# Attention and gated feed-forward layer on 8 cores: where the last scores of a period stand around a change of query bank

### Which function is being tuned?

```python
def attn(x, Wq, Wk, Wv, Wo):
    Q, K, V = (proj(W) for W in (Wq, Wk, Wv))   # (B, 16, T, 64)
    O = causal_softmax(Q @ K.T / 8) @ V         # online softmax by blocks of 128
    return merge_heads(O) @ Wo.T

def ffn(x, w_gate, w_up, w_down):               # int weights, scaled by 1/127
    h = silu(x @ wg.T) * (x @ wu.T)
    return h @ wd.T

x = layernorm(x + attn(x, ...))
x = layernorm(x + ffn(x, ...))
```

### Which lines change?

There are two edits, both in the loop over periods. In a period whose `fresh` begins a new bank, the first value halves of all of `fresh` are issued together, and the last scores follow them. In a period whose `now` begins a new bank, the last scores are issued behind both pieces of filler, where they were between the two.

```diff
@@ -905,9 +905,8 @@
                 following(now[1:2])
                 if more and pieces_now > 1:
                     fill(1)
-                firsts(fresh[:1])
+                firsts(fresh)
                 following(now[2:])
-                firsts(fresh[1:])
             else:
                 seconds(begun[:2])
                 following(now[:1])
@@ -917,9 +916,15 @@
                 firsts(fresh[2:])
                 settle(tick[0])
                 more = fill(1)
-                following(now[1:][-1:])
+
+
+                bank_next = bool(now) and plan[now[0]]["first"]
+                if not bank_next:
+                    following(now[1:][-1:])
                 if more and pieces_now > 1:
                     fill(1)
+                if bank_next:
+                    following(now[1:][-1:])
             begun, fresh = fresh, now
```

### What does the profiler show before the change?

One profiled execution on the slowest core, in us unless ns is written; L12 is line 12 of the kernel. 1 busy time (PEld: TensorE's weight loads), 2 busy tenths in 40 slices (PEclk: granted clock), 3 DMA queues, 4 the chain that ended last, 5 costly groups with the idle time before them and its releaser, 6 DMA issues.

```text
span 1344.5 us, 26677 instructions; the slowest of 8 cores (1333.4 to 1344.5 us)
## 1 busy us (share of the span) xinstructions
PE 1258.3 (94%) x9968; PEld 684.6 (51%) x9968; DVE 474.7 (35%) x871; ACT 713.3 (53%) x792; POOL 99.9 (7%) x194
## 2 busy tenths in 40 slices
PE   4989999999999999999887988999999999999997
PEld 2645656656556566565443543444444444444443
DVE  1444344343443444434232666112222222132223
ACT  0058878888788788888797836112011311311123
POOL 2000000000000000000110000210011001101100
PEclk9999999999999999999997989999999999999999
DMA  9914323434243342334991010762055324513412
GB/s 154 166 23 52 54 49 57 57 57 57 41 64 53 53 64 41 49 43 64 183 179 39 10 71 10 263 214 79 29 146 155 110 72 150 168 50 117 152 62 109
DMA packets 39448, 119.85 MB, mean 89 GB/s; under 512 B 13344, under 2 KB 13344, under 8 KB 37152
## 3 DMA queue, kind: packets, MB, share of 16 engines
q0 software_dynamic: 24672, 100.68, 35.2%
q1 hardware_dynamic: 14656, 17.47, 4.4%
HBM read 145.13 MB, written 27.39 MB: 128 GB/s over the span
## 4 chain that ended last, share of the span: by engine, by line
PE 83%; DMA 6%; ACT 4%; DVE 3%; issue 3%; POOL 0%; DVEq 0%; ACTq 0%; SPq 0%; POOLq 0%
PE pp L352 18%; PE ops L675 15%; PE dps L1120 12%; PE gps L1060 12%; PE ups L1066 12%; PE sps L625 8%; ACT pt L633 3%; DMA xb<-xP 3%; PE dps L964 3%; DMA lb<-linvd 2%; DMA linvd<-rcol 1%; DVE kbuf L368 1%; PE pp L311 1%; PE pp L272 1%; DVE ofm L716 0%
## 5 line engine op out<-in xcount | busy, mean ns | idle before, releaser
L633 ACT ACTIVATE pt<-sps,cbias 128x1024 bf16<-128x1024 f32 x544 | 578.7, 1115 | 113.5 <-PE sps L625 105.8
L675 PE MATMUL ops<-pt,vbuf 64*65 64x512 bf16 (+3 forms) x2560 | 337.7, 347 | 12.6 <-DVE rcol L700 6.9
L1072 ACT ACTIVATE sgb<-gps 128x512 bf16<-128x512 f32 x96 | 57.3, 597 | 369.0 <-PE gps L1060 369.0
L625 PE MATMUL sps<-qbuf,kbuf 64*128 64x512 bf16 (+3 forms) x1280 | 224.0, 349 | 12.2 <-ACT pt L633 11.4
L352 PE MATMUL pp<-xb,wkq 64*128 64x512 bf16 x1344 | 191.0, 378 | 19.1 <-DVE kbuf L368 14.3
L675 PEld LDWEIGHTS ops<-pt,vbuf 64*65 64x65 bf16 x2560 | 157.1, 108 | 98.3 <-issue 33.2
L1060 PE MATMUL gps<-x1T,wgu 128*128 128x512 bf16 x768 | 182.9, 381 | 2.8 <-ACT sgb L1072 2.8
L1066 PE MATMUL ups<-x1T,wgu 128*128 128x512 bf16 x768 | 181.7, 379 | 0.0
L1120 PE MATMUL dps<-wd,hbuf 128*128 128x512 bf16 x768 | 166.4, 379 | 0.0
L1075 DVE SCALAR_TENSOR_TENSOR hbuf<-ups,sgb 128x512 bf16<-128x512 f32 x96 | 66.4, 692 | 264.6 <-PE ups L1066 260.2
L1060 PEld LDWEIGHTS gps<-x1T,wgu 128*128 128x128 bf16 x768 | 75.3, 98 | 94.1 <-issue 4.6
(11 more groups left out here) (71 smaller groups left out, 624.1 us busy)
## 6 DMA issues: line engine op xcount, KB each, us to landing
wgu<-wgub POOLq DMA_DIRECT2D x96, 512.0 KB, 3.9
wgub<-wguP POOLq DMA_DIRECT2D x24, 512.0 KB, 7.1
xb<-xP POOLq DMA_DIRECT2D x8, 1024.0 KB, 36.8
lb<-linvd SPq DMA_DIRECT2D x32, 256.0 KB, 3.8
x<-xtok POOLq DMA_DIRECT2D x16, 512.0 KB, 10.6
yout<-x SPq DMA_DIRECT2D x15, 512.0 KB, 2.6
wdb<-wdP POOLq DMA_DIRECT2D x12, 512.0 KB, 7.3
wd<-wdb POOLq DMA_DIRECT2D x6, 1024.0 KB, 7.1
```

Of the source, the lines that this page charges most:

```text
L625: mm = pe.matmul(buf[:, h * 512 + so:h * 512 + so + w], kt[r, kb * 128:kb * 128 + 128], qt[r, g * 512 + q0:g * 512 + q0 + w], start=True, ...
L633: exp_at[j] = s_act.inc(act.activation(pt[j % NPT][:, :], buf[:, :], AF.Exp, bias=cbias[p % 2][:, 0:1]))
L675: mm = pe.matmul(ops[:, h * 512 + q0:h * 512 + q0 + w], vt[r, c0:c0 + 65], pt[j % NPT][r, h * 512 + so:h * 512 + so + w], start=(s["first" ...
L1072: gps_free[0] = s_act.inc(act.activation(sgb[j][:, :], gps[:, :], AF.Silu, scale=QS))
```

### What were the times without the change?

| what | value |
|---|---|
| time, median of 3 runs | 1341.56 us (1340.66 to 1342.15) |
| the profiled execution's own time | 1345.58 us |
| span of its slowest core (core 3) | 1344.5 us; the eight cores 1333.4 to 1344.5 us |
| PE matmul busy | 1258.3 us, 94% |
| ACT busy | 713.3 us, 53% |
| DVE busy | 474.7 us, 35% |
| mean granted TensorE clock, by core | 0.986 to 0.991 |
| exp on ACT (L633) | 544 of them, mean 1115 ns |
| share of the chain that ended last | PE 83%, DMA 6%, ACT 4%, DVE 3%, issue 3% |

### What was expected?

The prediction took TensorE (PE) to bound the attention, with some slack on ACT. It summed 8 us of drain plus 3.5 for the buffer less 3.5 for ACT to some 8 us: 1333.5 us, between 1328 and 1341.

### Did it help?

New time over old: 0.9967, so close to no change.

The kernel with the change takes 1338.19 us (median; the kernel before 1342.21 us beside it). The ratio is 0.9967, with a 95% interval of 0.9958 to 0.9975: faster by 4.4 us by the ratio, by 4.0 us by the two medians. The forecast was 8 us.

A forecast was written before the change was run, and what follows sets the result against it.

The forecast's parts named there:

- PE bounds the attention: In the attention, TensorE holds 83% of the chain of waits, so what counts is its idle time removed at bank changes.
- The term for the buffer: First filler behind a bank change: emptying its PSUM buffer starts 0.2 us earlier; some 20 changes give 3 to 4 us.
- The term for the drain: At a new bank's next period head, PE's 0.33 us wait for its value matmuls is mostly covered: 24 times, 8 us.
- The price for ACT: Behind bank changes, later scores delay their exps; ACT lags 0.1 to 0.2 us at two scores, costing 3 to 4 us.
- The way to a slower time: Later scores starve ACT at all 31 bank changes by 0.5 us more than is won back: 1345 us; slower 0.07.

### Why was the prediction right in direction and twice too large?

The main cause of the gain of 4.4 us (0.33%) is that the pair of last scores, moved behind both pieces of filler, gives DVE 0.2 us more to empty the projections' PSUM buffer, for which the first filler behind the bank change waits. With that edit alone the kernel took 0.9967 of the time before, as with both edits, and the wait at a change from 13 to 21 steps fell from 0.63 to 0.41 us. Over 21 such places on core 3 the time from the scores to the filler fell by 4.1 us with that edit alone. With the other edit alone, the value halves of a new bank issued together, the kernel took 0.9998 of the time.

- That PE bounds the attention, and that idle time at the bank changes is what counts: right. The busy time of PE and the instructions stayed the same, and the stage of five passes between the fourth and the 25th copy of `ops`, the PSUM tile of the value matmuls, became 3.9 us shorter.
- The term for the buffer, 3 to 4 us: right in mechanism and a little small. It came from 0.2 us at each of some 20 changes. The move of the scores behind the filler alone shortened that stage by 4.7 us. A kernel in which the two pieces were joined but the scores stood ahead of them kept the wait of 0.62 us, and two joined pieces and a pair of scores took the same 1.94 us as scores between the pieces, so it is the place of the scores that pays. That kernel took 1366.21 us, since the scores met a running exp.
- The term for the drain, the wait of PE at a period's head for its own last value matmul, 24 times 0.33 us, 8 us: here the prediction failed. The drain is real and fell to 0.12 us, so 0.21 us were won at a place and not 0.33 us; the prediction itself says that 0.2 us of work cover it, which makes 5 us. It was not kept either. Scores issued behind two more groups of value matmuls start their exp later, and the scores two steps on, which need the same PSUM buffer, then start 0.14 us late; the next filler starts another 0.13 us late. From the second scores of the bank's first period to the next filler the time went from 4.00 to 4.05 us with this edit alone at the changes from 5 to 13 and from 13 to 21 steps, and from 4.13 to 4.03 us at the change from 21 to 29, where no new group of projections begins. Over 15 such places it went from 60.6 to 60.8 us. Net, the term is 0 and not 8 us.
- The price for ACT, 0.1 to 0.2 us at the second and third scores behind the change, 3 to 4 us: the size at one place was right (0.14 us), but it was paid at one pair of scores a change. With exps of 832 columns in place of 1024 the same edit shortened the stage by 2.4 us, so with the full exps ACT takes back some 2.7 us there.
- What was missed is the second loss. The filler's late start stays with short exps (0.33 us behind value matmuls of 0.22 us) and goes (0.22 us) when PE no longer waits, at the head of a projection group, for loads that it had waited for already. So it is the waits that cost. The rows of PE's queue show why: the four waits ahead of that filler start 0.11 us apart; in the kernel before they are done over 0.4 us ahead of the filler, and with the value halves joined the last stands 0.1 us ahead of it, since the queue has just stood for the exp that the scores ahead of it need.
- The way to a slower time that was named, 0.5 us at each of 31 bank changes, would be 15.5 us and so 1357 us, not the 1345 us beside it. It did not come.

With the drain at nothing, and the price for ACT spent inside that term, what is left of the sum is the buffer's term of 3 to 4 us, beside a measured gain of 4.4 us. The direction came right by the smaller of the two terms, while the larger one gave nothing; that the time fell inside the range is in part luck. With both edits the stage is 0.8 us longer than with the moved scores alone, while the joined value halves alone made it 0.3 us longer; each stage was measured in one execution, and whether the two numbers differ stays open.

### What carries over to other kernels?

A matmul of an independent kind is worth most between the end of a group whose buffer must be emptied and the group that needs the buffer again; count which copy or exp each moved matmul feeds, and who next needs that one. A drain that is removed is a gain only if the next wait in the row has slack: add start to start over several instructions, not the single gap. Waits that are always met are not free at places where the engine's queue is short of work; leave out those that the same engine has met before.

### What did the runs show of the hardware?

- The waits on semaphores stand in PE's queue as instructions of their own, and where several follow each other they start mostly 0.11 us apart, even if the semaphores have long been reached. In the kernel before, four of them were done over 0.4 us ahead of their filler and cost nothing. Where the queue had no such lead, two waits on semaphores that had long been reached cost 0.11 us at one place (0.33 us became 0.22 us, where the matmuls ahead set the pace), and leaving them out at the head of every projection group took 9.5 us of 436.08 us in the stage. The Trainium skill, Perfetto Trace Analysis, section Identifying Dependency Chains, says that an instruction which waits on several engines may have separate semaphore instructions put ahead of it; the trace agrees: ahead of the filler stand four such rows, and two where two waits were left out.
- From the end of the cast that empties a buffer to the first filler matmul it is 0.48 us in the kernel before (371.43 plus 0.69 is 372.12; the filler starts at 372.60), with four waits to work off, the first of them the one for the cast. At a change from 21 to 29 steps it is 0.47 us with four waits (306.92 to 307.39 with the first edit and short exps), and 0.26 us with two (299.76 to 300.02). At the change from 13 to 21 steps the two waits left out shortened the wait of that filler from 0.63 to 0.50 us.
- Two filler pieces without a break and then scores took exactly as long as scores between the pieces (1.94 us): a change of the kind of matmul cost nothing that can be seen.
